# Gate recurrence of a two-layer network: from single channel tiles to channel pairs with a two-sided scan and a Newton reciprocal

### What is the reference?

```python
def gate(f, w, u, time_emb):                  # used once for each of the 4 sublayers
    tf = sigmoid(sum(time_emb, -1))[:, None, None]
    decay = exp(-exp(w)) * (0.5 + 0.5 * tf)   # one number per row and channel
    ek = exp(minimum(f, 30.0)); ekv = ek * f
    nf, df = scan over t:  a = a * decay + ekv ; b = b * decay + ek
    nb, db = the same from the last t to the first
    euk = exp(minimum(u + f, 30.0))
    num = nf + nb - ekv + euk * f
    den = df + db - ek + euk
    return num / maximum(den, 1e-8) * (0.8 + 0.2 * tf)
```

### What was edited?

A unit is now a pair of channel tiles (128 x 2 x 512), 32 in all: 2 in the prologue, 4 for each attention row (1 ahead, 3 spread over 21 steps each), 14 in the expert stage, each spread over four token blocks. The elementwise instructions take both tiles at once. The forward scan stays; the backward scan now runs over the forward result, scaled by 1 - decay^2 on ScalarE (a fourth number beside decay, u and scale), and starts from the forward result's last element, so that it gives the two-sided sum in one pass and the two adds of forward and backward parts fall away. The clamp of u + f becomes a minimum inside the two instructions that use euk. The reciprocal becomes a seed on ScalarE, exp(-ln(den)), and one Newton step on VectorE; the scale is stored with its sign turned. GpSimd no longer takes part. The prologue's two units are interleaved instruction by instruction.

```diff
-FIRST = NC
-BESIDE = 8
-LATER = NLAYER * NK - FIRST - NB * BESIDE
+E30 = 10686474581524.463
+PW = 4
+FIRST = NC // 2
+BESIDE = 4
+LATER = NLAYER * NK // 2 - FIRST - NB * BESIDE
...
+                for n in "FABEDN":
+                    W[s][n] = sb(f"wk{phase}_{n}{s}", [P, 2, T], stack=stack)
+                W[s]["par"] = sb(f"wk{phase}_par{s}", [P, 2, PW], stack=stack)
+        def flat(a):
+            return a[:].rearrange("p j t -> p (j t)")
+        def wkv_load(sp, i, s, k):
+            sp.wait_ge(wk_out[s], ZERO + i)
+            sp.dma_start(W[s]["F"][:], io["f"][bass.ds(k, 2)].rearrange("a p t -> p a t")
...
+        def wkv_exp(act, i, s):
             w = W[s]
+            act.wait_ge(wk_min[s], ZERO + 2 * i + 2)
+            act.activation(flat(w["A"]), flat(w["A"]), ACT.Exp).then_inc(wk_exp[s], 1)
+            for j in range(2):
+                act.activation(w["E"][:, j, :], w["F"][:, j, :], ACT.Exp, bias=w["par"][:, j, 1:2]).then_inc(wk_exp[s], 1)
+        def wkv_scale(act, i, s, n):
+            w, j = W[s], n % 2
+            src, dst = (w["D"], w["A"]) if n < 2 else (w["N"], w["B"])
+            act.wait_ge(wk_fw[s], ZERO + 4 * i + n + 1)
+            act.activation(dst[:, j, 0:T - 1], src[:, j, 0:T - 1], ACT.Copy, scale=w["par"][:, j, 3:4]
+                           ).then_inc(wk_sc[s], 1)
+        def wkv_seed(act, i, s):
             w = W[s]
+            act.wait_ge(wk_den[s], ZERO + i + 1)
+            act.activation(flat(w["A"]), flat(w["D"]), ACT.Ln).then_inc(wk_ln[s], 1)
+            act.wait_ge(wk_ln[s], ZERO + i + 1)
+            act.activation(flat(w["A"]), flat(w["A"]), ACT.Exp, scale=-1.0).then_inc(wk_rec[s], 1)
+        def wkv_vector(dve, i, s, lk, own):
             w = W[s]
+            F, A, B, E, D, N = (w[n] for n in "FABEDN")
+            d = [w["par"][:, j, 0:1].to_broadcast([P, T]) for j in range(2)]
+            dve.wait_ge(wk_load[s], ZERO + 16 * i + 16)
+            dve.tensor_copy(w["par"][:].rearrange("p j f -> p (j f)"),
+                            par[:].rearrange("p a f -> p (a f)")[:, bass.ds(lk * PW, 2 * PW)]).then_inc(wk_min[s], 1)
+            dve.tensor_scalar(flat(A), flat(F), 30.0, None, ALU.min).then_inc(wk_min[s], 1)
+            yield
+            dve.wait_ge(wk_exp[s], ZERO + 3 * i + 1)
+            own(dve.tensor_tensor(flat(B), flat(A), flat(F), ALU.mult))
+            yield
+            dve.wait_ge(wk_min[s], ZERO + 2 * i + 2)
+            for j in range(2):
+                dve.tensor_tensor_scan(D[:, j, :], d[j], A[:, j, :], 0.0, ALU.mult, ALU.add).then_inc(wk_fw[s], 1)
+                yield
             own.sync()
+            dve.wait_ge(wk_store[s], ZERO + 16 * i)
+            for j in range(2):
+                dve.tensor_tensor_scan(N[:, j, :], d[j], B[:, j, :], 0.0, ALU.mult, ALU.add).then_inc(wk_fw[s], 1)
+                yield
+            dve.wait_ge(wk_exp[s], ZERO + 3 * i + 3)
+            own(dve.scalar_tensor_tensor(flat(F), flat(E), E30, flat(F), ALU.min, ALU.mult))
             yield
+            for n in range(4):
+                j = n % 2
+                acc, add = (D, A) if n < 2 else (N, B)
+                dve.wait_ge(wk_sc[s], ZERO + 4 * i + n + 1)
+                own(dve.tensor_tensor_scan(acc[:, j, T - 2::-1], d[j][:, 0:T - 1], add[:, j, T - 2::-1],
+                                           acc[:, j, T - 1:T], ALU.mult, ALU.add))
+                yield
             own.sync()
+            own(dve.scalar_tensor_tensor(flat(D), flat(E), E30, flat(D), ALU.min, ALU.add))
             yield
             own.sync()
+            dve.tensor_scalar(flat(D), flat(D), 1e-8, None, ALU.max).then_inc(wk_den[s], 1)
             yield
+            own(dve.tensor_tensor(flat(N), flat(N), flat(F), ALU.add))
+            yield
+            dve.wait_ge(wk_rec[s], ZERO + i + 1)
+            own(dve.tensor_tensor(flat(B), flat(D), flat(A), ALU.mult))
             yield
             own.sync()
+            own(dve.scalar_tensor_tensor(flat(B), flat(B), 2.0, flat(A), ALU.subtract, ALU.mult))
             yield
             own.sync()
+            dve.scalar_tensor_tensor(flat(N), flat(N), w["par"][:, 0, 2:3], flat(B), ALU.mult, ALU.mult
                                      ).then_inc(wk_out[s], 1)
             yield
+        WKV_OWN = 10
...
-                    with act.Fori(0, FIRST // 2) as i:
+                    for s in range(2):
+                        wkv_exp(act, 0, s)
+                    for n in range(4):
                         for s in range(2):
-                            wkv_scalar(act, i, s)
+                            wkv_scale(act, 0, s, n)
+                    for s in range(2):
+                        wkv_seed(act, 0, s)
...
                     wk = Steps(dve, wk_own)
-                    with dve.Fori(0, FIRST // 2) as i:
-                        wk.enter(i, 2 * WKV_OWN)
-                        for s in range(2):
-                            for _ in wkv_vector(dve, i, s, i * 2 + s, wk):
-                                pass
-                        wk.leave(FIRST // 2)
+                    units = [wkv_vector(dve, 0, s, 2 * s, wk) for s in range(2)]
+                    for _ in range(17):
+                        for unit in units:
+                            next(unit)
...
-    AHEAD = 2
+    AHEAD = 1
     PACE = STEPS // (BESIDE - AHEAD)
-    PIECES = 15
+    PIECE_AT = [0, 2, 3, 4, 5, 6, 7, 8, 9, 10, 11, 12, 13, 14, 17, 18, 19]
+    SCALAR_AT = {1: ["exp"], 4: [0], 5: [1], 6: [2], 7: [3], 14: ["seed"]}
...
                 def row(b, last=False):
-                    for j in range(AHEAD):
-                        wkv(b, j)
+                    for part in ("exp", 0, 1, 2, 3):
+                        wkv(b, 0, part)
                     for tt in range(NT):
                         evict(b, use_v[tt], v[:, tt, :])
+                    wkv(b, 0, "seed")
                     evict_q(b, 0)
...
-                        if s % PACE == 1 and s // PACE < BESIDE - AHEAD:
-                            wkv(b, s // PACE + AHEAD)
+                        if s // PACE < BESIDE - AHEAD:
+                            for part in SCALAR_AT.get(s % PACE, ()):
+                                wkv(b, s // PACE + AHEAD, part)
...
                 def row(b, last=False):
-                    ahead = [tile(b, j) for j in range(AHEAD)]
-                    for pieces in ahead:
-                        next(pieces)
-                        next(pieces)
-                    for pieces in ahead:
-                        for _ in pieces:
-                            pass
+                    for _ in tile(b, 0):
+                        pass
...
                                 beside = tile(b, s // PACE + AHEAD)
-                            for _ in range(2 if k == 0 else 0 if k == 1
-                                           else (PIECES - 2) * (k - 1) // (PACE - 2) - (PIECES - 2) * (k - 2) // (PACE - 2)):
+                            if k in PIECE_AT:
                                 next(beside)
...
-        UN = 4
+        UN = 8
...
                         for q in range(UN):
                             load(i * UN + q + 2, i * (UN // 2) + q // 2 + 1, q % 2)
                             store(i * UN + q, q % 2)
-                            if q >= 2:
-                                m, lk = wkv_at(i, q - 2)
-                                g["wkv_store"](sp, m, q - 2, lk)
+                            if q % 4 == 3:
+                                m, lk = wkv_at(i, q // 4)
+                                g["wkv_store"](sp, m, q // 4, lk)
                                 if base:
-                                    g["wkv_load"](sp, m + 1, q - 2, i * 2 + q + FIRST + NB * BESIDE - base)
...
+                            unit = (act, wkv_at(i, q // 4)[0], q // 4)
                             act.wait_ge(b_gate[p], ZERO + m + 1)
                             act.activation(sl[p][:], ps_g[p][:, 0:I], ACT.Silu).then_inc(b_sl[p], 1)
+                            if tiles and q % 4 == 1:
+                                g["wkv_scale"](*unit, 0)
+                            if tiles and q % 4 == 3:
+                                g["wkv_seed"](*unit)
                             if q < UN - 1 or not last:
                                 evict_x(n + 1, m + p, 1 - p)
-                            if tiles and q % 2 == 0:
-                                g["wkv_scalar"](act, wkv_at(i, q // 2)[0], q // 2)
+                            if tiles and q % 4 == 0:
+                                g["wkv_exp"](*unit)
+                            if tiles and q % 4 == 1:
+                                g["wkv_scale"](*unit, 1)
+                                g["wkv_scale"](*unit, 2)
                             if q or not first:
                                 evict_y(n - 1, m - 1 + p, 1 - p)
+                            if tiles and q % 4 == 1:
+                                g["wkv_scale"](*unit, 3)
                     evict_x(0, 0, 0)
```

(101 more changed lines are left out.)

34 lines of the change are left out of this document (8 added, 26 removed).

### Where does the old version spend its time?

The page is one execution under the profiler, slowest core; times in us unless marked ns, Lnnn a source line. Parts: engine busy times, 40 slices in busy tenths (PEclk is TensorE's granted clock), DMA queues, the critical chain, the costliest instruction groups (busy, mean ns, idle before and its releaser), DMA issues. The chain is left out here.

```text
span 2912.9 us, 27737 instructions
## 1 busy us (share of the span) xinstructions
PE 2327.8 (80%) x8214; PEld 1288.2 (44%) x8215; DVE 1907.4 (65%) x2294; ACT 983.8 (34%) x1849; POOL 552.3 (19%) x327
## 2 busy tenths in 40 slices
PE   0698898988986999788798899978587786667883
PEld 0365564664652534355454455547332232223331
DVE  8676976877751321478697792122599999927776
ACT  1354452552432200133232332210454544323320
POOL 0100000000001135101001000017265656610000
PEclk9998988998898999899899999989898998989896
DMA  2412012111003023525425322226311302030101
GB/s 84 175 38 88 29 37 88 44 71 46 23 8 119 1 77 154 169 99 193 144 86 185 108 86 72 65 95 199 138 62 69 119 14 116 0 109 0 29 15 29
DMA packets 110488, 238.97 MB, mean 82 GB/s; under 512 B 11249, under 2 KB 28145, under 8 KB 106289
## 3 DMA queue, kind: packets, MB, share of 16 engines
q1 hardware_dynamic: 90672, 169.49, 16.8%
q0 software_dynamic: 19712, 68.17, 7.0%
HBM read 157.67 MB, written 79.95 MB: 82 GB/s over the span
## 5 line engine op out<-in xcount | busy, mean ns | idle before, releaser
L1360 PE MATMUL bank<-v_h,ident 128*128 128x512 f32 x512 | 268.9, 675 | 124.5 <-POOL v_h L1305 124.5
L1305 POOL TENSOR_TENSOR v_h<-v_h,v_C 128x2048 f32<-128x2048 f32 x64 | 301.6, 4713 | 216.0 <-DVE v_h L1516 216.0
L1516 DVE TENSOR_TENSOR_SCAN v_h<-bank,v_dBu 128x1024 f32<-128x1024 f32 x128 | 288.4, 2271 | 1.0 <-ACT bank L1435 0.8
L1435 ACT ACTIVATE bank<-v_delta,v_A 128x511 f32<-128x511 f32 x256 | 165.9, 681 | 250.5 <-DVE v_h L1516 250.4
L1092 PE MATMUL bank<-wd,hT 128*128 (+1 forms) x480 | 236.2, 630 | 6.7 <-DVE hT L1166 6.4
L1360 PEld LDWEIGHTS bank<-v_h,ident 128*128 128x128 f32 x512 | 107.3, 216 | 282.1 <-POOL v_h L1305 153.0
L1071 PE MATMUL bank<-wg,xgT 128*128 x640 | 208.4, 469 | 21.5 <-DMA wd<-in_WdT 17.2
L455 PE MATMUL bank<-kT,qT 128*128 128x128 f32 (+3 forms) x512 | 217.4, 511 | 3.5 <-ACT kT L527 3.5
L1077 PE MATMUL bank<-wu,xgT 128*128 x640 | 202.6, 459 | 0.0
L466 PE MATMUL bank<-ident,prob 128*128 128x128 f32 x640 | 132.4, 308 | 80.3 <-ACT probT L560 47.8
L479 PEld LDWEIGHTS bank<-v,probT 128*128 128x128 f32 x1280 | 182.3, 211 | 0.6 <-ACT probT L560 0.6
(11 more groups left out here) (296 smaller groups left out, 4027.6 us busy)
## 6 DMA issues: line engine op xcount, KB each, us to landing
Xe_scratch<-zeros SPq DMA_DIRECT2D x16, 1280.0 KB, 11.5
xg<-Xe_scratch SPq DMA_DIRECT2D x80, 256.0 KB, 2.8
Ye_scratch<-ys SPq DMA_DIRECT2D x80, 256.0 KB, 2.1
v_B<-BC_scratch SPq DMA_DIRECT2D x16, 1024.0 KB, 6.7
v_C<-BC_scratch SPq DMA_DIRECT2D x16, 1024.0 KB, 4.7
wg<-in_WgT POOLq DMA_DIRECT2D x16, 704.0 KB, 6.3
wu<-in_WuT POOLq DMA_DIRECT2D x16, 704.0 KB, 7.6
wka_f<-in_f SPq DMA_DIRECT2D x32, 256.0 KB, 2.8
```

Of the source, the lines that this page charges most:

```text
L1305: pool.tensor_tensor(hc, hc, Cm[:, gr * GN:gr * GN + GN, :], ALU.mult).then_inc(v_hc, 1)
L1360: mm = pe.matmul(ps_y[n % 2], ident[:], h[i % RING][:, k, :], start=False, stop=gr == NG - 1 and k == GN - 1, skip_group_check=True)
L1435: ins = act.activation(dA[q % 2][:, j * T + 1:(j + 1) * T], delta[b % 2][:, c, 1:], ACT.Exp, scale=A[:, c, n + j:n + j + 1])
L1516: dve.tensor_tensor_scan(h[i % RING][:, 2 * q:2 * q + 2, :].rearrange("p n t -> p (n t)"), dA[q], dBu[i % 2][:, 2 * q:2 * q + 2, :].rearra ...
```

### How fast was the old version?

| what | value |
|---|---|
| time, median of 3 runs | 2935.31 us (2918.95 to 2949.85) |
| the profiled execution: time, span | 2914.52 us, 2912.9 us |
| busy: TensorE (PE), VectorE (DVE), ScalarE (ACT), GpSimd (POOL) | 2327.8, 1907.4, 983.8, 552.3 us |
| mean granted TensorE clock | 0.914 of full speed |
| DVE busy in 250 to 920 us (attention) | 457.0 of 670 us; PE 573.2 |
| DVE busy in 1190 to 1640 us (expert blocks with gate tiles) | 340.8 of 450 us; PE 382.1, clock 0.93 |
| the same in 1640 to 1860 us | 120.4 of 220 us; PE 213.5, clock 1.00 |
| one gate tile in the expert stage, its VectorE instructions at their mean durations, summed | 14.7 us |
| hT copy (L1163), once for each of 80 blocks: first and last start | 1207.2 and 1944.0 us |
| two successive gate products (L1071) of the expert stage at full clock, start to start | 1259.10 to 1267.18, 8.1 us |

### Did it help?

Change in run time: +1.9%.

The changed kernel takes 2981.63 us (median of 4 runs, 2974.16 to 2997.8) against 2940.64 us of the kernel before on the same chips (2918.95 to 2949.85): 1.0187 times, 95% interval 1.0139 to 1.0234. It is slower by about 2%, where 2845 us had been forecast. The profiled executions lie further apart than the medians (2996.2 against 2912.9 us of span), since one is the longest on record of the changed kernel and the other is shorter than any of the four of the kernel before: the attention rows that take 594 us in this trace of the kernel before took 613 us in a later trace of the same code, while those of the changed kernel took 653 and 654 us in two traces.

What follows compares the result with a forecast made beforehand. Three stages, each with its own limit: VectorE in the expert stage (TensorE after the change), TensorE's waits at the start and at attention row starts. 60 + 25 + 20 - 15 = 90 us less: 2845 us, range 2795 to 2895.

Steps and rivals of the forecast that it cites:

- Two table loads and a seed of about 5 us, at perhaps 2 us of stall each for twelve seeds, net plus 15 us: Attention steps: Ln and Exp load tables, about 5 us per seed, 2 us stall each, partly returned by lighter VectorE: plus 15.
- The way to the other side that the forecast named: 16 attention seeds stall softmax 5 us each (plus 80), loads and evictions eat expert gain: 2970 us; slower by over 1%: 0.03.
- In the expert stage VectorE sets the pace, and making it lighter gives 60 us: Expert stage: 56 blocks with tiles fall from 9.7 us towards TensorE's 8.1; 1.1 of 1.6 us credited per block: minus 60.
- Token loads now queue behind 512 KB transfers: Expert stage: token loads, already waited for 59.6 us, queue behind gate transfers, so only 1.1 of 1.6 us per block credited.
- The prologue gives back 25 us: Start: TensorE waits 80.3 us for first attention weights; two interleaved pairs cost about 40 us instead of some 65: minus 25.
- One pair ahead instead of two tiles gives 20 us at the row starts: Attention row starts: TensorE waits 30.8 us in all for first probabilities; 5 us a row comes back: minus 20 us.
- A pair costs VectorE about 20 us instead of 29.5: Expert stage: without reciprocals and with halved fixed costs, a pair takes about 20 us, a block 6.3 us of VectorE.

Runs made afterwards that it cites:

- the set of the edit: Changed kernel with one activation table for the gate's exponentials and Ln, loaded so none loads between softmax steps: 2903.25 us, 0.9908 of before.

### Why was the prediction wrong?

The forecast was 2845 us, a gain of 90 us; the change cost 41 us. The main cause: the seed exp(-ln(den)) on ScalarE, put between softmax steps, holds ScalarE for 4.7 us (two activation table loads of 1.28 us and two passes of 1.06 us), TensorE waits 3.6 to 4.5 us behind it, and the matmuls after the wait run at a granted clock of 0.50, for twelve of the next 16 us where it was followed (146 to 158 us). In the attention stage the mean clock of three rows fell from 0.90 to 0.84 and the three rows went from 594 to 653 us. Without the seed the rest of the change ran them in 572 us and the whole kernel in 2881.9 us; with the seed kept but both functions in one table, loaded by hand, the whole ran in 2903.3 us. A copy of the block whose result nothing reads, put into the kernel before, cost it 93 us.

Step by step:

- *Two table loads and a seed of about 5 us, at perhaps 2 us of stall each for twelve seeds, net plus 15 us.* The block's size was right (4.7 us), the consequence mis-sized. The sum had the stall alone, as 2 us instead of 4.0 on average (48 us for the twelve), and no term for the clock, which was about half: of the 81 us more that three rows took than without the seed, 43 were the same matmuls done slower. When TensorE was kept at work through the stall with spare products, the kernel gained 44 us with ScalarE held just as long. The term was 27 us a row and 100 us in the whole time, not 15. The way to the other side that the forecast named (16 seeds that stall for their full 5 us, the expert stage's gain eaten, 2970 us) came within 12 us of the outcome, with a chance of 3%. That was partly luck: each stall was 4.0 us and not 5, and the clock, which that way did not name either, made up the rest.
- *In the expert stage VectorE sets the pace, and making it lighter gives 60 us.* The stage took 736.8 us before and 740.5 us after. The step that failed is that the 1.6 us per block between 9.7 and 8.1 us were put down to VectorE since its own sum came to 19.4 us for two blocks. That sum held 2.3 us of waiting; without them VectorE's work is 17.1 us, 8.55 us a block and 0.45 above TensorE's 8.1, some 25 us over 56 blocks (an estimate from the rows of the kernel before). The token loads stood behind output stores and gate transfers in SyncE's queue, and when they were issued two blocks earlier the kernel before lost 45 us of the stage without any change to VectorE. With early loads in both kernels the change gave the stage 25 us (691.4 against 666.0 us).
- *Token loads now queue behind 512 KB transfers.* The mechanism was named and priced at 0.5 us per block, 28 us. The waits for tokens came to 71.7 us in 19 places (59.6 us in 23 before) and, with the slow matmuls after each, took the whole gain. Issued earlier, the changed kernel got 75 us faster.
- *The prologue gives back 25 us.* The wait for the first weights went from 80.3 to 67.1 us, so 13 us. The two interleaved seeds load tables too: with one table for both it went to 62.8 us.
- *One pair ahead instead of two tiles gives 20 us at the row starts.* The 30.8 us for the first probabilities vanished, but waits for the evictions of v and k rose from 6.9 to 23.5 us, so it gave 14 us. ScalarE now does the pair's exponentials and copies ahead of the evictions of v: without the seed that wait stayed 17.0 us, and only the one on k fell back to 3.5.
- *A pair costs VectorE about 20 us instead of 29.5.* This was right: a pair of the expert stage took 20.0 us, and 261 us of busy time fell away. With the reciprocal back on VectorE and early token loads the kernel took 2808.4 us against 2894.0 us of the kernel before with the same early loads, 86 us less. That this is near the 90 us of the forecast is luck: it is not the change as forecast, and the expert stage's part in it is 29 us, not 60.

Ahead of this it could have been read: the timeline of the kernel before already showed six expert products that took 5.30 us in place of 2.74 right after a 7 us wait for tokens (granted clock 0.50 from 1240 to 1250 us), and in the attention rows, whose mean clock was 0.90, matmuls at a granted 0.50 (317 to 321 us).

```profile
1244.01 1.12 PE L1064 MATMUL bank<-ident,xg 128*128 128x128 f32 x4 [6.96 <-DMA xg<-Xe_scratch]
...
1244.91 5.30 PE L1092 MATMUL bank<-wd,hT 128*128 x6
```

The trace of the changed kernel has two table loads at each seed, 32 times; with the set of the edit loaded explicitly a seed between softmax steps had none and one of the expert stage had one, of 1.28 us. Windows of 8 us of the changed kernel show the clock fall at one seed after another: 1.00 before a stall (128 to 136 us) and 0.57 after (144 to 160 us), and at the next seed 1.00 before (184 to 192 us) and 0.50 after (200 to 208 us).

### What carries over to other kernels?

In a chain where TensorE waits for ScalarE at every step, price a block put between the steps by what TensorE does afterwards, not by ScalarE's busy share: here blocks of 4.7 us cost 7 to 8 us each. Look for the table loads of every function that is added, and for one table that holds them all (here two loads of 1.28 us a seed, and 78 us less with one table). Before crediting a lighter engine with the gap between two paces, issue the loads of that stage earlier in both kernels; what then remains is nearer to the engine's share (25 us here, where 60 had been credited).

### What did the runs show of the hardware?

In one stretch the clock stayed down though TensorE had work: in the changed kernel it was granted 0.50 from 224 to 256 us, four windows of 8 us in which the profile counts TensorE as busy for 6.8 to 8.0 us each.

```profile
224.00:232.00 8.00, 7.32 (x26) 5.31 (x27) 4.06 (x7) 5.03 (x13) 0.00 (x0) 0.50 0.00 0
232.00:240.00 8.00, 6.76 (x28) 5.41 (x28) 4.18 (x6) 6.96 (x13) 0.00 (x0) 0.50 0.00 1
240.00:248.00 8.00, 8.00 (x32) 6.08 (x31) 6.82 (x7) 3.02 (x11) 0.00 (x0) 0.50 0.00 0
248.00:256.00 8.00, 8.00 (x29) 5.62 (x28) 5.11 (x8) 2.69 (x9) 0.00 (x0) 0.50 0.00 0
```

What ends such a stretch was not tried. And matmuls whose result is thrown away can pay: four spare products in each of 12 stalls made the changed kernel 44 us faster.

A table load cost ScalarE 1.28 us each time, and the pass behind it followed at once: a load from 139.65 to 140.93 us, its Ln from 140.94.
